# Float32 score products on row tiles of 32 in an attention and look-up layer on eight cores

## The edit

The stack and its copies go. The projected queries and keys are kept in plain float32, and each head's scores are a float32 product over its own 32 rows of the array, for two heads at a time. The masks, now 256 and 512 columns wide in bfloat16, are written to PSUM first. Maxima are taken for two heads in one instruction, the reciprocals on 8 values a row, then widened by ScalarE. The look-up has three more buffers, so that no leaf waits for a selection of its own tile; three of each eight leaves go to ScalarE, and the four that VectorE made go to the others. The first slot starts with 12 projection steps fewer behind it.

```diff
@@ scores on TensorE
-            def scores(s):
-                g, h = divmod(s, GH)
-                if h % 2 == 0:
-                    pe.wait_ge(stacked[h // 2], (g + 1) * 6 * 16)
...
-                    pe.wait_ge(exp_done[0], s)
-                if s >= 2:
-                    pe.wait_ge(exp_done[1], s - 1)
-                qs, ks = stack_of[g % 2][:, h, 0:QN], stack_of[g % 2][:, h, QN:QN + SEQ]
-                first_and_third = ks.rearrange("r (t c) -> r t c", c=P)[:, 0:TILES:2, :]
-                second = banks[SECOND_BANKS[s % 2]]
-                pe.matmul(first_ps[:, 0:QN], qs[:, 0:P], first_and_third, start=True, stop=False)
-                pe.matmul(first_ps[:, 0:P], identb[:, :], mask_qk[:, :], start=False, stop=True)\
-                    .then_inc(scores_done[0], 1)
-                pe.matmul(second, qs[:, P:QN], ks, start=True, stop=False)
-                pe.matmul(second[:, P:2 * P], identb[:, :], mask_qk[:, :], start=False, stop=True)\
-                    .then_inc(scores_done[1], 1)
+            def scores(pair):
+                g, h = divmod(2 * pair, GH)
+                pe.wait_ge(qk_kept, qk_count(g, K))
...
+                    pe.wait_ge(exp_done[0], 2 * pair)
+                    pe.wait_ge(exp_done[1], 2 * pair)
+                def product(e, t):
+                    rows_of = slice((h + e) * HD, (h + e + 1) * HD)
+                    qs, ks = qk[rows_of, g % 2, t * P:(t + 1) * P], qk[rows_of, g % 2, QN:QN + SEQ]
+                    if t == 0:
+                        return pe.matmul(first_ps[:, e * QN:(e + 1) * QN], qs,
+                                         ks.rearrange("r (t c) -> r t c", c=P)[:, 0:TILES:2, :],
+                                         start=False, stop=(e == 1))
+                    return pe.matmul(banks[e], qs, ks, start=False, stop=True)
+                for e in range(2):
+                    pe.matmul(first_ps[:, e * QN:(e + 1) * QN].rearrange("p (t c) -> p t c", c=P), identb[:, :],
+                              mask_first[:, :, :], start=(e == 0), stop=False)
+                for e in range(2):
+                    pe.matmul(banks[e], identb[:, :], mask_second[:, :, :].rearrange("p t c -> p (t c)"),
+                              start=True, stop=False)
+                product(0, 0).then_inc(strip_done, 1)
+                product(1, 1).then_inc(scores_done[1], 1)
+                product(0, 1).then_inc(scores_done[1], 1)
+                pe.wait_ge(strip_done, pair + 1)
+                product(1, 0).then_inc(scores_done[0], 1)
@@ the loop over slots on TensorE (ScalarE's exponentials move from s + 1 to s + 2)
-                if s + 1 < HEADS:
-                    scores(s + 1)
+                if s % 2 == 0 and s + 2 < HEADS:
+                    scores(s // 2 + 1)
@@ sync engine: the twelve copies of each group into the stack are gone
-            def stack(g):
-                sp.wait_ge(qk_lo_done, qk_count(g, K))
...
-                for h in range(GH):
-                    for part in range(3):
-                        sp.dma_start(stack_of[g % 2][part * HD:(part + 1) * HD, h, :].bitcast(F32),
-                                     qk_parts[h * HD:(h + 1) * HD, part, :].bitcast(F32))\
-                            .then_inc(stacked[h // 2], 16)
@@ projections leave PSUM once (ScalarE); the low part on VectorE is gone
-                act.activation(hi, proj_bank(m).unsqueeze(1).to_broadcast([P, 2, hi.shape[2]]), ACT.Identity,
-                               bias=bias[:, m, g:g + 1]).then_inc(qk_hi_done, 1)
+                act.activation(projected(g, m), src, ACT.Identity, bias=bias[:, m, g:g + 1],
+                               scale=SCALE if m == K else 1.0).then_inc(qk_kept, 1)
-            def qk_lo_part(g, m):
-                dve.wait_ge(qk_hi_done, qk_count(g, m))
-                dve.scalar_tensor_tensor(low_part(m), proj_bank(m), bias[:, m, g:g + 1],
-                                         high_parts(m)[:, 0].bitcast(F32), ALU.add, ALU.subtract)\
-                    .then_inc(qk_lo_done, 1)
@@ maxima and reciprocals
-            def maximum(s):
...
-                    dve.tensor_reduce(neg_max[par][:, t:t + 1], src, AXIS.X, ALU.max, negate=True)\
+            def maximum(pair):
+                for t, src in enumerate((first_ps, second_ps)):
+                    dve.wait_ge(scores_done[t], (pair + 1) * (1 + t))
...
+                    dve.tensor_reduce(neg_max[pair % 2][:, t, :], src[:, :].rearrange("p (e k) -> p e k", e=2),
+                                      AXIS.X, ALU.max, negate=True).then_inc(max_done[t], 1)
-                dve.reciprocal(attT[:, g, :].rearrange("p (t h d) -> p t h d", t=OWN, h=GH),
-                               sums[g % 2][:, :, :].unsqueeze(3).to_broadcast([P, OWN, GH, HD])).then_inc(inv_done, 1)
+                dve.reciprocal(inv_sum[g % 2][:, :, :], sums[g % 2][:, :, :]).then_inc(inv_done, 1)
+            def widen_inverse(g):                      # on ScalarE
+                act.wait_ge(inv_done, g + 1)
+                act.activation(attT[:, g, :].rearrange("p (t h d) -> p t h d", t=OWN, h=GH),
+                               inv_sum[g % 2][:, :, :].unsqueeze(3).to_broadcast([P, OWN, GH, HD]),
+                               ACT.Copy).then_inc(inv_widened, 1)
@@ look-up of the 4-bit weights
-STEPS_FIRST = 4 * STEPS + STEPS_SLOT
+STEPS_FIRST = 4 * STEPS
-        look = [sb(f"look{i}", [P, D], I32) for i in range(3)]
+        look = [sb(f"look{i}", [P, D], I32) for i in range(6)]
-LEAF_AFTER = [2, 2, 2, 2, 2, 4, 5, 6]
+def leaf_after(o, j):
+    return o * DQ_OPS + {4: 2, 6: 1}.get(j, 0) if o else DQ_AHEAD
-    if o >= DQ_FIRST:
-        return BY_POOL
-    return BY_VECTOR if o == DQ_FIRST - 1 and j >= 4 else (BY_SCALAR, BY_POOL)[j % 2]
+    if (o, j) >= (DQ_FIRST - 1, LEAVES // 2):
+        return BY_SCALAR if j in (0, 3, 6) else BY_POOL
+    return (BY_SCALAR, BY_POOL)[j % 2]
+                if o + 1 < OTILES:          # in dequantize(o), ahead of its last two selections
+                    spread(o + 1, 0)
+                    yield
+                    isolate()
+                    yield
```

More of the change, by code:

```diff
@@ L94 @@
 DQ_FOUR_SLOTS = 7
-LEAF_AFTER = [2, 2, 2, 2, 2, 4, 5, 6]
-LEAVES = len(LEAF_AFTER)
+DQ_AHEAD = 2
+LEAVES = SPAN // 2
 WIDE_BITS = 8
@@ L134, in leaves_of_chunk, with scalar_leaves @@
     return [(o, j) for j in range(lo, hi)]
-BY_SCALAR, BY_POOL, BY_VECTOR = range(3)
+BY_SCALAR, BY_POOL = range(2)
 def leaf_engine(o, j):
-    if o >= DQ_FIRST:
-        return BY_POOL
-    return BY_VECTOR if o == DQ_FIRST - 1 and j >= 4 else (BY_SCALAR, BY_POOL)[j % 2]
+    if (o, j) >= (DQ_FIRST - 1, LEAVES // 2):
+        return BY_SCALAR if j in (0, 3, 6) else BY_POOL
+    return (BY_SCALAR, BY_POOL)[j % 2]
 def leaf_number(o, j):
     return sum(leaf_engine(*divmod(i, LEAVES)) == leaf_engine(o, j) for i in range(o * LEAVES + j + 1))
-def key_chunk(n):
-    return n == qk_chunk(K) or (n >= QK_CHUNK + V_CHUNK and n < F_CHUNK and (n - QK_CHUNK) % 2 == K)
+def scalar_leaves(s):
+    late = [(o, j) for o in range(DQ_FIRST - 1, OTILES) for j in range(LEAVES)
+            if (o, j) >= (DQ_FIRST - 1, LEAVES // 2) and leaf_engine(o, j) == BY_SCALAR]
+    return [(o, j) for o, j in late
+            if 1 + next((i for i in range(HEADS) if dq_until(i - 1) >= leaf_after(o, j)), HEADS) - 1 == s]
 def by_vector(n):
@@ L173, in transpose_plan @@
         elif o < OTILES - 1:
-            first = next(s for s in range(SLOTS) if dq_until(s) >= (o + 1) * DQ_OPS) + 1
+            first = next(s for s in range(SLOTS) if dq_until(s) >= looked_up(o)) + 1
         else:
@@ L231, in build @@
         qk_base = (nc.sbuf_base + 31) // 32 * 32
-        qk_parts = sb("qk_parts", [P, 3, QN + SEQ], F32R)
+        qk = sb("qk", [P, 2, D])
         w_parts = nc.alloc_sbuf_tensor_at("w_parts", [P, 2, D], F32R, offset=qk_base)
[L234 to L237, removed]
+        probs_base = (nc.sbuf_base + 31) // 32 * 32
+        probs = sb("probs", [P, TURNED, 6 * P])
+        turned_probs = sb("turned_probs", [P, TURNED, 6 * P])
+        w_stack = nc.alloc_sbuf_tensor_at("w_stack", [P, 2, D], F32R, offset=probs_base)
+        x1T = nc.alloc_sbuf_tensor_at("x1T", [P, 2, KT, QN], F32R, offset=probs_base + 2 * D * 4)
+        blocks = probs[:, TURNED - 1, 0:QN]
         xT_pairs = [xT_hi[:, 2 * i:2 * i + 2, :].rearrange("p k t -> p (k t)") for i in range(4)]
@@ L241, in build @@
         w_lo += [xT_pairs[1], xT_pairs[3], w_parts[:, 1], w_stack[:, 1]]
-        neg_max = [sb(f"neg_max{i}", [P, OWN]) for i in range(2)]
+        neg_max = [sb(f"neg_max{i}", [P, OWN, 2]) for i in range(2)]
         sums = [sb(f"sums{i}", [P, OWN, GH]) for i in range(2)]
-        probs_first = sb("probs_first", [P, QN])
-        probs_second = [sb(f"probs_second{i}", [P, SEQ]) for i in range(2)]
-        turned_probs = [sb(f"turned_probs{i}", [P, 6 * P]) for i in range(TURNED)]
+        inv_sum = [sb(f"inv_sum{i}", [P, OWN, GH]) for i in range(2)]
```

(159 more changed lines are left out.)

146 lines of the change are left out of this document (50 added, 96 removed).

## The computation

```python
# x: (4, 512, 1024); 32 heads of 32
x = x + attention(layernorm(x))      # causal softmax(q k^T / sqrt(32)) v, then Wo and bo
h = layernorm(x)
w_l = lut4[o, code]                  # code: 4 bit planes of qweight, 1024 x 1024 weights
w_h = lut8[o, code8]                 # 8 bit planes
y = where(norm(h) > 64, h @ w_h.T, h @ w_l.T) + bias
x = x + y
```

## Where the time went without the edit

| | |
|---|---|
| Median of 3 runs | 289.25 us (288.97 to 290.09) |
| Profiled execution, its own time | 290.0 us |
| Its span on the slowest core | 288.2 us (cores 284.5 to 288.2) |
| TensorE busy | 247.1 us (86%) |
| VectorE busy | 230.8 us (80%) |
| ScalarE busy | 146.9 us (51%) |
| GpSimd busy | 118.1 us (41%) |
| Chain that ended last | PE 41%, DVE 21%, POOL 20%, issue 8%, ACT 5%, DMA 3% |

### Its profile

How to read it: one execution, slowest core, us unless ns; L and a number is a source line. 1 busy time by engine, 2 the same in 40 slices (tenths; PEclk the granted TensorE clock), 3 DMA queues, 4 the chain that set the end, 5 groups by cost and what they waited for, 6 DMA issues and landing times.

```text
span 288.2 us, 4150 instructions; the slowest of 8 cores (284.5 to 288.2 us)
## 1 busy us (share of the span) xinstructions
PE 247.1 (86%) x1465; PEld 189.7 (66%) x1465; DVE 230.8 (80%) x286; ACT 146.9 (51%) x275; POOL 118.1 (41%) x77
## 2 busy tenths in 40 slices
PE   0389999999899899599869997898689979997991
PEld 0378878888788688488757785786456534465780
DVE  1789788888859998997899998978988980689521
ACT  1235761452596757728826966467364631560500
POOL 3240464662630039903960498039409930001100
PEclk9999999999999999869997999799779999999997
DMA  6669655202504606506507546053068461001622
GB/s 151 201 159 329 201 129 207 82 2 73 155 3 108 201 3 162 160 15 151 159 14 158 213 104 214 2 131 108 16 150 275 164 125 23 0 0 16 131 75 77
DMA packets 16824, 33.48 MB, mean 116 GB/s; under 512 B 7824, under 2 KB 7824, under 8 KB 16800
## 3 DMA queue, kind: packets, MB, share of 16 engines
q1 hardware_dynamic: 16064, 31.02, 37.6%
q0 software_dynamic: 736, 2.15, 4.0%
HBM read 22.67 MB, written 1.05 MB: 82 GB/s over the span
## 4 chain that ended last, share of the span: by engine, by line
PE 41%; DVE 21%; POOL 20%; issue 8%; ACT 5%; DMA 3%; DVEq 0%; SPq 0%; ACTq 0%
POOL look L562 15%; PE k_ps L1125 4%; PE q_ps L1125 4%; DVE neg_max L842 3%; POOL ffn_w L562 3%; DMA ffn_w<-x 3%; PE pt_ps L1212 3%; DVE w_lo L414 2%; PE first_ps L1269 2%; PE second_ps L1269 2%; PE first_ps L1251 2%; PE tr_ps L1176 2%; PE pt_ps L1165 2%; DVE ln_bn L792 2%; PE second_ps L1251 2%
## 5 line engine op out<-in xcount | busy, mean ns | idle before, releaser
L562 POOL TENSOR_SCALAR look<-masks,lut_diff,lut 128x1024 f32<-128x1024 uint16 x40 | 84.2, 2114 | 30.9 <-DVE masks L888 24.7
L562 POOL TENSOR_SCALAR ffn_w<-masks,lut_diff,lut 128x1024 f32<-128x1024 uint16 x5 | 8.7, 1738 | 68.9 <-DVE masks L888 68.9
L678 ACT ACTIVATE probs_first<-first_ps,neg_max 128x256 f32<-128x256 f32 x32 | 15.2, 475 | 40.8 <-DVE neg_max L842 19.1
L1125 PE MATMUL q_ps<-xT_hi,w_hi 128*128 128x256 f32 x64 | 22.3, 348 | 10.5 <-DVE qk_parts L830 8.3
L864 DVE COPY_PREDICATED ffn_w<-masks,look 128x1024 int32<-128x1024 uint16 x16 | 26.2, 1637 | 4.4 <-POOL look L562 3.2
L1125 PE MATMUL k_ps<-xT_hi,w_hi 128*128 128x512 f32 (+1 forms) x72 | 29.3, 407 | 0.0
L864 DVE COPY_PREDICATED look<-masks,look 128x1024 int32<-128x1024 uint16 x16 | 22.3, 1393 | 7.5 <-POOL look L562 7.3
L1125 PE MATMUL k_ps<-xT_lo,w_hi 128*128 128x512 f32 (+1 forms) x72 | 27.1, 377 | 0.0
L1125 PE MATMUL k_ps<-xT_hi,w_lo 128*128 128x512 f32 (+1 forms) x72 | 27.1, 376 | 0.0
L686 ACT ACTIVATE turned_probs<-pt_ps 128x768 f32<-128x768 f32 x32 | 26.0, 812 | 1.0 <-PE pt_ps L1165 1.0
L864 DVE COPY_PREDICATED spare<-masks,look 128x1024 int32<-128x1024 uint16 x16 | 23.1, 1441 | 0.7
(11 more groups left out here) (261 smaller groups left out, 669.7 us busy)
## 6 DMA issues: line engine op xcount, KB each, us to landing
stack<-qk_parts SPq DMA_DIRECT2D x96, 96.0 KB, 2.2
early<-w_chunks SPq DMA_DIRECT2D x16, 512.0 KB, 5.3
w_raw<-w_chunks SPq DMA_DIRECT2D x12, 512.0 KB, 4.7
ffn_w<-x SPq DMA_DIRECT2D x4, 512.0 KB, 5.0
late<-w_chunks SPq DMA_DIRECT2D x2, 512.0 KB, 6.1
last<-w_chunks SPq DMA_DIRECT2D x2, 512.0 KB, 8.3
late<-x SPq DMA_DIRECT2D x2, 512.0 KB, 9.0
late<-bo POOLq DMA_DIRECT2D x2, 512.0 KB, 6.3
```

Of the source, the lines that this page charges most:

```text
L562: pool.tensor_scalar(look_buffer(o, LEAF_TO[j]).bitcast(F32), low_bit, lut_diff[:, o, j:j + 1], lut[:, o, 2 * j:2 * j + 1], ALU.mult, ALU. ...
L678: act.activation(dst[:, :], src, ACT.Exp, bias=neg_max[s % 2][:, t:t + 1], accum_out=sums[g % 2][:, t, h:h + 1]).then_inc(exp_done[t], 1)
L1125: return pe.matmul(proj_bank(n % 2)[:, t0:t1], w[:, kt * P:(kt + 1) * P], xt[:, kt, t0:t1], start=start, stop=(i == STEPS - 1 and t1 == (Q ...
```

## Forecast, written ahead of the run

The prediction took TensorE to bound the slots: about 128 us of work plus some 10 us of idling and slow clock make 138 us against 139, so 1 to 2 us faster, 287.5 us, range 281 to 297.

## Measured

Run time went up by 0.6%.

Over 20 runs of each, the changed kernel took 292.0 us (289.46 to 321.22) and the kernel before 289.76 us (288.5 to 291.53). The ratio is 1.006, with a 95% interval of 1.0033 to 1.0086: slower, by little. The profiled execution took 290.49 us, 1.5 us less than the median of its kernel, while the profiled one of the kernel before took 290.0: the two profiles stand closer together than the two kernels.

A forecast was written before the change was run, and what follows sets the result against it.

The forecast's parts named there:

- Where TensorE is bound: In the 32 slots, TensorE's work grows to about 128 us and now bounds them.
- the idle time and slow clock: TensorE's loss in the slots, 16.5 us idling and about 10 us by clock, falls from 26 to some 10 us.
- two row tiles to run side by side: Score products on two row tiles overlap as the value products' column tiles do, taking 1.3 us a pair.
- The strongest way to the other side: Row tiles do not overlap, up to 1.3 us more a pair, or waits lower the clock: about 298 us; slower 0.37.
- The price of a pair: TensorE's scores for two heads take 2.0 us, 0.9 to 1.0 more than before, 15 us over 16 pairs.
- The masks: 1536 mask columns a pair on TensorE take at most 0.8 us, nearer 0.65.
- The products: A pair's float32 score products on TensorE take 1.3 us with two row tiles side by side.
- 128 us of work: TensorE's work in the slots: about 113 us at full clock before, plus 15 us for the new scores.
- 10 us of loss: TensorE's idling and slow clock left in the slots after the change, some 10 us.
- a balance of two terms: In the slots, 15 us of added TensorE work against the 26 us of idling and slow clock to win back.
- The term for the added work: TensorE's extra score work in the slots, 0.9 to 1.0 us a pair, 15 us over 16 pairs.

## Review

### Why the prediction was right about the limit and wrong in its sign

**The main cause.** The change made TensorE the limit of the 32 slots, and charged it as much as it gave back. The float32 score products cost it about 1.2 us a pair of heads more than before, 19 us over 16 pairs. Over the whole span, TensorE's busy time less what the slow clock took (247.1 us less 4.2% of 288.2; 256.6 less 0.9% of 288.6) was about 235 us before and is about 254 us after: 19 us more work, by this estimate from the profiles. What it lost by idling and by the clock, the rest of the span, went from 53 to 35 us: 18 to 19 us less. As the two spans are equal, these two figures have to cancel; that each of them is worth time is shown by runs. The charge is real: with the score products in float32r, which halves their time to 0.74 us a pair and drops their low parts, the kernel took a factor of 0.967 of the changed one's time, 9.6 us less. The gain is real: the narrow reciprocals and VectorE's four leaves moved to GpSimd, alone in the kernel before, gave 6.6 us. What the other reliefs give by themselves was not measured.

**A second cost, from inside the reliefs.** The changed kernel without the late leaves on ScalarE took 285.42 us, 6 us less by the ratios. Three in eight of the late leaves (the entries of the look-up), 1.24 us each, stood on ScalarE ahead of exponentials on which the next pair's scores waited. The measured slowdown of 0.6% is smaller than this cost, so this one choice decides the sign: without it the change is 1.5% faster than the kernel before, by its ratio of 0.9848. With both costs taken out at once, float32r products and no late leaves on ScalarE, the kernel took 275.44 us beside 292.80 for the changed one, 17.4 us less against 9.6 + 6 for the two alone: they are two costs and not one seen twice.

**Where TensorE is bound, and that the tiles overlap: right.** The prediction took the slots to become bound by TensorE, with the idle time and slow clock going down from 26 to about 10 us. On the profiled core they went to 7.8 us of idling and 1 to 2 us of clock, and the chain that ended last went from 41% over TensorE to 73%. It took two row tiles to run side by side, by the value products in four column tiles. They do: a pair's 1536 columns of float32, 2.6 us in a row at 0.86 us for 512, took 1.49 us, and records of the two tiles start 0.004 us apart. The Trainium skill says the same in TensorEngine Tiling (Array Packing), Key Properties: tiles operate independently, and different tiles load and multiply in parallel. The trace agrees for float32, with the 1.49 us beside 2.6. In float32r the same products took 0.74 us, no less than in a row (0.66): in the order of this kernel the tiles gain nothing there. The strongest way to the other side that the prediction named, products in a row and 298 us, did not come. (Its sum was loose: 1.3 us a pair more would be 21 us, some 308 us, and 298 stands outside its own range.)

**The price of a pair: short.** It was set at 2.0 us, or 0.9 to 1.0 more than before, 15 us in all. To the next projection step it measured 2.16 us, and 2.36 with the slower steps behind it, 1.2 more than before, 19 us in all. The masks were right (0.66 us). The products took 1.49 us where 1.3 was forecast. Both tiles work from the start of a pair's products to their end; the 0.2 us are two gaps of 0.10. The first record of a 512-column product is followed by the second after 0.53 us, where the next one follows after 0.43, and the last is followed by the next projection step after 0.52. What fills these gaps is not shown. The second head's product into the bank that both heads share waits in the program until the first head's is done. The Trainium skill, in TensorEngine Tiling (Array Packing), Gotcha 1, says that different row tiles cannot access the same PSUM bank simultaneously. No run here tried it, and in the float32 records the wait costs nothing that can be seen: the product starts at 129.07 us, where the product ahead of it on its tile, begun at 128.63 or 128.64, has just had its 0.43 us.

**The step that failed.** The forecast set 128 us of work and 10 us of loss against 139 us, and so read a gain of 1 to 2 us from a balance of two terms of 15 to 26 us. The term for the added work was too small, 15 us where 17 to 19 were measured, and those 2 to 4 us are all of that gain. The 10 us of loss were named and not worked out. On the profiled core they came out at 9.2, but by luck. The prediction put the leaves that ScalarE has to make at nothing, though ScalarE's busy time in the slots rose from 87.9 to 105.3 us, and these leaves alone cost 6 us; without them the loss in the slots is 5 us and the kernel is faster, as was forecast. And it reckoned with one core, while the metric is the slowest of eight. In the ten repeated runs of the changed kernel a quarter of the core records had a lower clock and spans 3.7 us above the rest. The slowest of these cores that was profiled lost 13 us in the slots, 7.7 by idling and 5.6 by its clock of 0.96. On that chip, in the counted runs, the median core went from 285.8 to 287.0 us with the change, and the distance from it to the slowest core from 2.1 to 3.6.

**The range held the time; the sign did not.** A forecast of 1 to 2 us faster with a chance of 0.46 for faster and 0.37 for slower was a near tie, and a near tie is what came, on the other side.

### What to carry to other kernels

Before relieving an engine that waits a lot, write down what the engine behind it will have to do when it no longer waits: here VectorE was freed of 23 us, and TensorE, busy for 86% of the span already, was given 19 us more to do. When work is moved off one engine, look at what it now stands ahead of in the order of the engine that takes it; 1.24 us leaves ahead of an exponential cost more than 2.2 us leaves on an engine for which hardly anybody waits. Try the parts of a combined change alone: a part of this one gave 2.3% in the old kernel while the whole gave nothing. And when the forecast is the small difference of two large terms, an error of a tenth in either of them decides the sign.

### What the runs showed of the hardware

TensorE's clock paid the change back in good part. In the slots it was 0.93 with 16.5 us of idling and 0.99 with 7.8 us. Where ScalarE's leaves held the scores for 1.6 us, six projection steps right behind ran at the lower level of 1.2 GHz, 2.86 us in place of 1.4 to 1.6, on the profiled core, and with the leaves moved the stretch showed 1.00. So a wait that the profile lists at 1.6 us cost about 3 us on some cores. The changed kernel was profiled twice. The Trainium skill, in TensorE: Matmul & The Clock Gate, Part 1, says that the default state is throttled and that activity releases it. On the slowest core of the second profile the trace agrees: its 0.83 in 190 to 200 us stands where TensorE was busy for 8.4 of 10 us, the 1.00 ahead of it where it was busy for 20.0 of 20. But as much idling does not always lower the clock. In the first profile four cores were busy for 8.4 of the same 10 us, and one of them shows 0.83 and the other three 1.00:

```profile
190.00:200.00 10.00, 8.40 (x41) 6.20 (x39) 5.88 (x7) 6.88 (x14) 4.45 (x3) 0.83 0.01 2
190.00:200.00 10.00, 8.40 (x50) 6.52 (x49) 5.96 (x7) 7.72 (x16) 4.58 (x3) 1.00 0.01 2
```

These are its cores 4 and 7. What makes one core fall and not the other is not shown.

A leaf of 128 x 1024 takes ScalarE 1.23 to 1.28 us every time. On GpSimd the same work took 1.19 us at least, 2.2 at the median and up to 4.5, and the kernel was still faster with it there. In the changed kernel each of the 22 longer leaves (above 1.4 us) ran beside at least 1.0 us of tensor products or selections on VectorE; but there was such work beside 4 of the 16 shorter ones too, in one case 1.05 us of it. So this alone does not tell when a leaf is long.
